# A state-space and channel-mix layer on one core: a reordered head and a tail with one store moved

**Profiler page.** How to read it: one execution, slowest core, us unless ns; L and a number is a source line. 1 busy time by engine, 2 the same in 40 slices (tenths; PEclk the granted TensorE clock), 3 DMA queues, 4 the chain that set the end, 5 groups by cost and what they waited for, 6 DMA issues and landing times.

```text
span 950.6 us, 15856 instructions
## 1 busy us (share of the span) xinstructions
PE 866.8 (91%) x5030; PEld 688.3 (72%) x5030; DVE 906.0 (95%) x989; ACT 846.4 (89%) x2058; POOL 891.1 (94%) x400
## 2 busy tenths in 40 slices
PE   8665688999999899999999899998999899999997
PEld 4345476867878687887868678786778768788885
DVE  4999999999999999999999999999999999999876
ACT  4586889999999899998999999998999999988865
POOL 3899999999999989999999989999999999999970
PEclk9878999999999999999999999999999999999999
DMA  7443555463544635454463634446354444535221
GB/s 217 153 167 127 199 199 190 149 237 140 184 159 180 239 147 185 181 176 159 178 241 149 224 147 170 166 178 246 148 185 180 177 163 173 201 144 191 102 88 44
DMA packets 49938, 163.60 MB, mean 172 GB/s; under 512 B 5248, under 2 KB 33152, under 8 KB 33600
## 3 DMA queue, kind: packets, MB, share of 16 engines
q1 hardware_dynamic: 48528, 161.27, 45.9%
q0 software_dynamic: 512, 1.31, 0.5%
q10 hardware_dynamic: 816, 0.02, 0.1%
HBM read 153.15 MB, written 9.44 MB: 171 GB/s over the span
## 4 chain that ended last, share of the span: by engine, by line
PE 48%; ACT 28%; DVE 14%; issue 9%; DMA 1%; SPq 0%; DVEq 0%; ACTq 0%
PE w_ps L1321 11%; PE y_ps L1312 10%; ACT da_ps L649 10%; PE w_ps L1345 6%; PE w_ps L1354 5%; PE w_ps L1357 5%; DVE da_ps L1027 4%; DVE hg L1043 3%; PE w_ps L1459 3%; DVE hg L1027 2%; PE w_ps L1363 2%; DVE hg L1034 2%; ACT xn_tok L588 2%; ACT h_tok L588 2%; ACT zs L710 1%
## 5 line engine op out<-in xcount | busy, mean ns | idle before, releaser
L539 POOL TENSOR_TENSOR dbx<-u,b_ring 128x1024 f32<-128x1024 f32 x255 | 599.0, 2378 | 8.5 <-DVE hg L1027 5.7
L649 ACT ACTIVATE da_ps<-delta,a_neg 128x512 f32<-128x512 f32 x512 | 340.5, 685 | 22.5 <-DVE hg L1034 7.1
L552 POOL TENSOR_TENSOR hg<-hg,c_ring 128x1024 f32<-128x1024 f32 x123 | 292.4, 2378 | 6.7 <-ACT carry L655 6.3
L1312 PE MATMUL y_ps<-ident,hg 128*128 128x128 f32 x2048 | 262.4, 278 | 10.7 <-POOL hg L552 10.7
L1312 PEld LDWEIGHTS y_ps<-ident,hg 128*128 128x128 f32 x2048 | 240.4, 144 | 37.4 <-issue 17.5
L1027 DVE TENSOR_TENSOR_SCAN da_ps<-da_ps,carry,dbx 128x512 f32<-128x512 f32 x201 | 247.5, 1273 | 2.9 <-ACT da_ps L649 2.9
L1027 DVE TENSOR_TENSOR_SCAN hg<-da_ps,carry,dbx 128x512 f32<-128x512 f32 x183 | 222.8, 1266 | 1.7 <-ACT carry L655 1.2
L1034 DVE TENSOR_TENSOR hg<-da_ps,c_ring 128x1024 f32<-128x1024 f32 x68 | 82.5, 1213 | 0.2
L1043 DVE TENSOR_TENSOR hg<-da_ps,c_ring 128x512 f32<-128x512 f32 x128 | 81.1, 676 | 0.0
L1027 DVE TENSOR_TENSOR_SCAN da_ps<-da_ps,dbx 128x512 f32<-128x512 f32 x64 | 75.6, 1213 | 3.0 <-ACT da_ps L649 2.9
L1321 PE MATMUL w_ps<-xnT_ring,w_in 128*128 128x512 f32 x120 | 61.7, 638 | 16.2 <-ACT xT L691 14.1
(11 more groups left out here) (207 smaller groups left out, 1341.9 us busy)
## 6 DMA issues: line engine op xcount, KB each, us to landing
c_ring<-bc_rows_dram SPq DMA_DIRECT2D x64, 1024.0 KB, 4.7
b_ring<-bc_rows_dram SPq DMA_DIRECT2D x63, 1024.0 KB, 6.7
xres<-in_L_attn_x_in_dram SPq DMA_DIRECT2D x16, 512.0 KB, 4.7
x_tok<-in_L_attn_x_in_dram SPq DMA_DIRECT2D x15, 512.0 KB, 6.0
out_dram<-r_out SPq DMA_DIRECT2D x15, 512.0 KB, 3.2
bc_rows_dram<-bc_rows SPq DMA_DIRECT2D x64, 16.0 KB, 5.5
w_in<-in_L_attn_W_in_dram SPq DMA_DIRECT2D x2, 256.0 KB, 4.3
x_tok<-in_L_attn_x_in_dram SPq DMA_DIRECT2D x2, 256.0 KB, 4.7
```

Of the source, the lines that this page charges most:

```text
L539: pool.tensor_tensor(dbx[:, n % X_RING, :, :], u[:, ip, :, :], b.to_broadcast([P, KH, LC]), ALU.mult).then_inc(s["dbx_done"], 1)
L552: pool.tensor_tensor(part, part, c_of(n).to_broadcast([P, KH, LC]), ALU.mult).then_inc(s["g_pool"], 1)
L649: act.activation(da_of(n, h), delta[:, ip, h, :], ACT.Exp, scale=a_neg[:, h, n:n + 1]).then_inc(s["da_ready"], 1)
L1312: last = pe.matmul(y_tok[:, b, h * P:(h + 1) * P], hg[:, n % H_RING, h, b * P:(b + 1) * P], ident[:, :], is_transpose=True, start=n == 0 a ...
```

**Starting point.**

| | before |
|---|---|
| median of 3 runs | 954.0 us |
| the profiled execution | 952.36 us |
| its span | 950.6 us |
| VectorE (DVE) busy | 906.0 us, 95% |
| GpSimd (POOL) busy | 891.1 us, 94% |
| TensorE (PE) busy | 866.8 us, 91% |
| ScalarE (ACT) busy | 846.4 us, 89% |
| chain that ended last | PE 48%, ACT 28%, DVE 14%, issue 9%, DMA 1% |
| a whole column: dbx (L539), times C (L552) on GpSimd | 2378 ns each |
| a half column: decay (L649), scan (L1027) | 685 ns, about 1250 ns |
| half a column times C on VectorE (L1043) | 676 ns |

**Computes.**

```python
def attn(x):                          # Mamba block, 16 states
    x_, z = split(x @ W_in)
    proj = x_ @ W_x                   # [dt | B | C]
    delta = softplus(proj[..., :D] @ W_dt + b_dt)
    dA  = exp(delta * A)              # A = -exp(A_log), per channel and state
    dBx = delta * x_ * B
    h_t = dA_t * h_(t-1) + dBx_t      # scan over the 2048 tokens
    y   = sum_n(h * C) + x_ * D_param
    y   = (y * silu(z)) @ W_out
    return layernorm(y + x) * ln_g + ln_b
def ffn(x):                           # RWKV channel mix, x_prev is the token before
    xr = mu_r * x + (1 - mu_r) * x_prev
    xk = mu_k * x + (1 - mu_k) * x_prev
    return sigmoid(xr @ W_r.T) * (relu(xk @ W_k.T) ** 2 @ W_v.T)
x = x + attn(layernorm(x))
x = x + ffn(layernorm(x))
```

**Change tried.** In the head, the order of PE becomes x0, column 0's B row, x1, column 1's B row, and only then the two remaining transposes of channel-mix weights. ACT copies column 0's B row and makes column 0's decays before it scales x0 and x1. DVE makes u0, then the norm of the second block, then u1; its scaling of W_k and W_v moves behind column 0's scans. In the tail, block 15's column 12 is multiplied by C on DVE instead of GpSimd. The products kact @ W_v of block 14 (late_v) leave step 15 and are done in close(), where two groups of idle-filling matmuls stood; the result goes through x_tok instead of r_out, and is finished on DVE behind the first half's mixes. The diff, without the list of semaphore names:

```diff
...
 HEAD_COLS = 2
 SPLITS = [[0, 2, 5, 6, 8, 11, 12, 14], [0, 2, 3, 5, 6, 8, 11, 12, 14]]
-LAST_SPLIT = [5, 6, 8, 9, 11]
+LAST_SPLIT = [5, 6, 8, 9, 11, 12]
 F32 = mybir.dt.float32
 ALU = mybir.AluOpType
...
 BANK = dict(x0=0, r1=2, r0=1, hT0=1, bc=2, dt1=0, k0=1, gT1=0, x1=0, gT0=0, hT1=1, v0=1, wo0=2, wo1=1, z1=2, k1=0,
             v1=2, dt0=2, xnT0=2, xnT1=0, z0=1)
-ACT_HEAD = dict(xnT0=2, xnT1=9, bc=9, sp0=9, sp1=10, rsq1=24, x1=25, col0=26, x0=28, col1=31)
-VEC_HEAD = dict(ffn0=2, second=6, u1=10, u0=21, small=25, ffn1=25, norm=30, ffn2=31)
-PE_HEAD = dict(xnT0=0, xnT1=0, ffn0=0, bc=4, dt0=5, dt1=6, x1=6, x0=7, ffn1=9, col0=9, col1=13, ffn2=13, z1=14, z0=15)
+ACT_HEAD = dict(xnT0=0, xnT1=0, bc=2, sp0=4, sp1=6, rsq1=7, col0=8, da0=9, x0=10, x1=12, col1=13)
+VEC_HEAD = dict(ffn0=2, second=4, small=5, u0=7, norm=8, u1=9)
+PE_HEAD = dict(xnT0=0, xnT1=0, ffn0=1, bc=2, dt0=3, dt1=4, x0=5, col0=6, x1=7, col1=8, ffn1=9, ffn2=10, z0=12, z1=13)
 ACT_TAIL = dict(prev=0, hT1=2, hT0=2, tanh=8, gT1=9, gT0=9, k1=11, sq20=12, sq21=13, rs2=14, k0=15, sum31=16,
                 late_prev=16, square=16, sum30=16, sum3_set=16, sq3=16, rs3=17, norm3=18, ev1=18, late_hT0=19,
                 late_hT1=19, ev0=22, late_k1=24, late_k0=27, late_square=27, late_tanh=31)
 VEC_TAIL = dict(mix1=2, mix0=2, gate=6, x21=15, x20=15, v1=17, v0=18, late_mix1=20, late_mix0=20)
 PE_TAIL = dict(hT0=0, hT1=0, r0=2, r1=2, gT0=3, gT1=3, wo0=4, wo1=4, k1=4, k0=5, xD=6, xa0=6, xa1=6, xo1=7, v0=7,
-               v1=7, late_hT1=9, xo0=9, late_hT0=9, late_k1=12, late_r0=12, late_k0=12, late_r1=13, late_v0=13,
-               late_v1=13)
-TAIL_BANK = dict(v1=2, v0=1, late_r1=1, hT0=0, k1=2, late_v0=0, late_hT1=0, gT1=1, r0=1, hT1=1, r1=0, late_k0=0, k0=0,
-                 late_hT0=2, wo0=1, late_k1=1, late_v1=1, late_r0=2, gT0=0, wo1=2)
+               v1=7, late_hT1=9, xo0=9, late_hT0=9, late_k1=12, late_r0=12, late_k0=12, late_r1=13)
+TAIL_BANK = dict(v1=2, v0=1, late_r1=1, hT0=0, k1=2, late_hT1=0, gT1=1, r0=1, hT1=1, r1=0, late_k0=0, k0=0,
+                 late_hT0=2, wo0=1, late_k1=1, late_r0=2, gT0=0, wo1=2)
 W_BANKS = 3
...
         out_ready = [sem(f"out_ready{v}") for v in range(2)]
         ln_nr = {ln: sem(f"ln{ln}_nr") for ln in nm}
         last_y = sem("last_y")
+        late_v_done, late_out = sem("late_v_done"), sem("late_out")
         (last_gated, last_turned, last_kept, last_wo, last_sq, last_lv2, last_rs2, last_g, last_x2, last_bn, last_mean,
          last_lv3, last_rs3, last_norm, last_hT, last_share, last_mix, last_k, last_r, last_relu, last_kact, last_tanh,
          last_v, last_gv, last_out) = [
...
         TAIL_UNITS = sorted(TAIL_BANK, key=PE_TAIL.get)
         MID = [unit for unit in UNITS if unit[:-1] in ("gT", "wo")]
         END = [unit for unit in UNITS if unit[:-1] in ("hT", "r", "k", "v")]
-        LATE = ["late_" + unit for unit in END]
+        LATE = ["late_" + unit for unit in END if unit[0] != "v"]
         PRE = [unit for unit in UNITS if unit not in MID + END]
         def at_start(t):
...
         WO_LAST = R_LAST = [da_ps[:, 2, :], work[0][:, :]]
         HT_LAST = [y_ps[:, v, :] for v in range(2)]
         V_LAST = [work[1 + v][:, :] for v in range(2)]
+        V_LATE = [V_LAST[0], K_LAST[1]]
         def v_block(v, b):
...
                     if start:
                         load_c(0, 1, True)
                 for mark, c in ended(t, end, late):
-                    for v in range(2):
-                        need_read(sp, t, f"{mark}v{v}")
-                    sp.dma_start(out_v[c], r_out[:, :, :]).then_inc(s["out_stored"], 16)
+                    if c < LAST - 1:
+                        for v in range(2):
+                            need_read(sp, t, f"{mark}v{v}")
+                        sp.dma_start(out_v[c], r_out[:, :, :]).then_inc(s["out_stored"], 16)
                     if late and c == LAST - 2:
                         sp.dma_start(xres[:, LAST % 2, :, :], x_v[LAST]).then_inc(s["xres_loaded"], 16)
                         need(sp, s["dbx_done"], NS * LAST + GN * (GROUPS - 1))
                         sp.dma_start(w_r_raw, halves(W_r)).then_inc(s["w_r_loaded"], 16)
             def close():
+                sp.wait_ge(late_out, 2)
+                sp.dma_start(out_v[LAST - 1], x_tok[:, :, :]).then_inc(s["out_stored"], 16)
                 sp.wait_ge(last_out[0], 1)
                 sp.dma_start(out_v[LAST][:, 0:2, :], r_out[:, 0:2, :]).then_inc(s["out_stored"], 16)
                 for j in range(2):
...
             act.dma_start(a_neg[:, :, :], halves(A_log)).then_inc(s["a_loaded"], 16)
             act.dma_start(d_par[:, :], column(D_param), allow_slow_non_contiguous=True).then_inc(s["a_loaded"], 16)
             act.preload_act_table_set(LN_EXP)
-            act.wait_ge(s["flags_done"], 1)
+            act.wait_ge(s["flags_done"], 2)
             def norm(dst, src, rs, nm, done):
...
             def exps(i, ip, n, h):
                 if i == 0 and n == 0:
-                    need_all_read(act, -1, [unit for unit in HEAD_UNITS if unit[0] != "z"])
+                    need_all_read(act, -1, ["dt0", "dt1"])
                     act.wait_ge(s["a_set"], 1)
+                elif i == 0 and n == 1:
+                    need_all_read(act, -1, ["x0", "x1"])
                 elif n == 0:
                     need_all_read(act, i - 1, ["dt0", "dt1"])
                 j, at = column_before(i, n, h)
...
                     act.activation(zs[:, to, 2 * m:2 * m + 2, :], by_block(bank(v, f"z{m}")), ACT.Tanh).then_inc(s[f"tanh{m}_done"], 1)
                 def tanh_r(mark, c):
-                    need(act, s["out_stored"], 16 * c)
+                    to = x_tok if mark else r_out
+                    if not mark:
+                        need(act, s["out_stored"], 16 * c)
                     for v in range(2):
                         need_ready(act, t, f"{mark}r{v}")
-                        act.activation(r_out[:, 2 * v:2 * v + 2, :], by_block(bank(t, f"{mark}r{v}")), ACT.Tanh,
+                        act.activation(to[:, 2 * v:2 * v + 2, :], by_block(bank(t, f"{mark}r{v}")), ACT.Tanh,
                                        scale=0.5).then_inc(read_sem(t, f"{mark}r{v}"), 1)
                 def at(stage):
...
                     ahead = column_at(t, par, n + 1, scan, pre, mid)
                     if half and scan and not ends(t) and n in split_of(t):
                         keep_split_carry(t, n)
-                    if ahead:
+                    if ahead and not start:
                         exps(*ahead, half)
                     if place == 0 and mid and not ends(t - 1):
                         for run in runs_of(whole_of(t - 1)):
...
                     if start and at("sp1"):
                         softplus(1)
                         act.preload_act_table_set(LN_EXP)
+                    if start and at("da0"):
+                        for h in range(KH):
+                            exps(0, nxt, 0, h)
                     if start and at("rsq1"):
                         first_rsqrt(1)
                     for m in range(2):
...
                 relu(0)
                 share(1, xk, omk, 0)
                 share(1, xr, omr, 1)
-                act.wait_ge(s["out_stored"], 16 * (NT - 1))
+                act.wait_ge(s["out_stored"], 16 * (NT - 2))
                 tanh(0)
                 relu(1)
                 tanh(1)
...
         @block.vector
         def _(dve):
-            dve.memset(kact[:, 0, :], 0.0).then_inc(s["warm_set"], 1)
+            dve.memset(kact[:, 0, :], 0.0).then_inc(s["flags_done"], 1)
             dve.memset(eps[:, :], EPS).then_inc(s["flags_done"], 1)
             for m in range(KH):
                 dve.memset(mixed[:, :, m, LC:LC + 1], 0.0).then_inc(mixed_prev[m], 1)
...
                         halve_w_z()
                     if start and at("second"):
                         first_moments(1)
-                    for m in range(3):
-                        if start and at(f"ffn{m}"):
-                            scale_ffn_weight(m)
+                    if start and at("ffn0"):
+                        scale_ffn_weight(0)
+                    if t == 0 and place == 0:
+                        scale_ffn_weight(1)
+                        scale_ffn_weight(2)
                     if start and at("norm"):
                         first_norm(1)
                     if start and at("small"):
...
                 def out_late(v):
-                    b = by_block(bank(LAST, f"late_v{v}"))
-                    part = r_out[:, 2 * v:2 * v + 2, :]
+                    b = by_block(V_LATE[v])
+                    part = x_tok[:, 2 * v:2 * v + 2, :]
                     need_read(dve, LAST, f"late_r{v}")
-                    need_ready(dve, LAST, f"late_v{v}")
+                    dve.wait_ge(late_v_done, v + 1)
                     dve.scalar_tensor_tensor(b, part, 1.0, b, ALU.add, ALU.mult).then_inc(s[f"gv{v}_done"], 1)
```

(31 more changed lines are left out.)

**Effect.** The kernel needs nearly the same time, 0.36% less.

The first series, ten runs of each kernel, gave a median of 949.18 us (947.09 to 953.21) for the changed kernel and 952.66 us (952.04 to 954.58) for the one before: a ratio of 0.9964, 95% interval 0.9952 to 0.9977, so about 3.4 us faster. A second series on another occasion, twelve runs of the changed kernel beside eighteen of the one before, gave 951.4 us against 953.2: 0.9976, 0.9962 to 0.9990. The profiled execution of the changed kernel took 947.09 us, the lowest of all; its span is 945.3 us against 950.6, so the two traces differ by more (5.3 us) than the medians do.

A forecast was written before the change was run, and what follows sets the result against it. The prediction took TensorE to bound the tail and GpSimd's run of dbx columns to pace the head's following columns, with every engine near 90% busy between. It summed 954.0 - 3.2 (tail) - 1.1 (head) = 949.7 us, range 947.4 to 951.9.

The forecast's parts named there:

- TensorE bounds y: Tail: TensorE's chain has no gap, late_v holds 3.50 us of it; removing it ends y's sum about 3.5 us sooner.
- GpSimd, relieved of column 12: Tail: GpSimd saves 2.35 us, later scans start 1.3 later; last product ends at 920.0, gate near 920.6 instead of 924.06.
- 3.46 were forecast: Tail: the forecast shift of the last gate's start, from 924.06 to near 920.6.
- the postponed output of block 14: In close: some 2.7 us meets a 2.27 us wait; second half's mix 0.5 us later, the end perhaps 0.2.
- B's row at 21.0, the scan at 23.9, GpSimd's run at 25.2: Head: these starts instead of 22.96, 26.86 and 26.30; GpSimd's run paces the following columns, so -1.1 us.
- The order of u1 and the norm: Head: second block's norm, 3.35 us beside GpSimd's first product, would run mostly clear of it, u1 done near 23.9.
- The slow case of the forecast: Norm still waits behind GpSimd, column 0 1 us later, VectorE 2 us more on tail's path: 957 us; slower had 0.05.
- a shift of the first column should pass through whole: Pipeline between head and tail: every engine near 90% busy, so the head's gain should reach the end undiminished.
- the head's 1.1 us: Head: forecast gain in total time from an earlier first scan and GpSimd's earlier run of dbx columns, -1.1 us.
- the tail's 3.2: Tail: forecast gain in total time from the earlier gate, after block 14's postponed output costs perhaps 0.2: -3.2 us.
- faster by more than 0.3%: Whole kernel: the outcome given chance 0.74, against 0.21 for within 0.3% and 0.05 for slower.

**Why the prediction was right, and where it was wrong.**

**The main cause.** The kernel is faster because block 14's value products (late_v) no longer stand on TensorE ahead of the last block's sum of y. The changed tail alone, on the old head, took 950.29 us against 952.82 (ratio 0.9971, 0.9962 to 0.9981), and a second series gave the ratio 0.9968; the whole change had 0.9964 and 0.9976 in its two series. From the square of block 13's activations to the last gate the traces have 73.12 us before and 69.99 to 70.00 in all four executions profiled with the whole new tail, and the gate to the end is 26.7 instead of 26.5.

**Forecast: TensorE bounds y, and late_v's sixteen matmuls, 3.50 us, can go.** Right. The chain of waits had TensorE without a gap there. With late_v moved but column 12 still on GpSimd, the gate came 2.33 us sooner; of the 1.17 us that are missing from 3.50, 0.79 were waits of TensorE for GpSimd. The other parts of the new tail (block 14's result kept elsewhere and finished later on VectorE) were not undone one by one; as the chain up to the gate was TensorE's alone for more than 20 us before the change, they had nothing to give there.

**Forecast: GpSimd, relieved of column 12, ends its last product at 920.0 on the clock of before, just in time; the gate at 920.6.** Nearly right: put on the clock of the trace before, which the changed kernel's trace led by 2.35 us at the square of block 13's activations, GpSimd ended at 920.02, and the gate began at 920.93. TensorE had to wait 0.21 us for GpSimd, and its half sum of column 15 took 0.64 us after that. The bound had changed hands: 3.13 us came where 3.46 were forecast. With nothing but column 12 put back on GpSimd, the gate came 0.80 us later. What the forecast did not see is that column 12 is only worth having once late_v is gone: alone, on the kernel before, it made the gate 1.20 us later, because VectorE's product holds a decay bank, and ScalarE's square and tanh, which late_v needs, come behind the decays.

**Forecast: the postponed output of block 14, 2.7 us, meets a wait of 2.27 us, delays the second half's mix by 0.5 and costs 0.2.** Right in the cost. VectorE ran it from 932.61 to 935.35, and the second half's mix followed at once at 935.27, 16.69 us behind the gate instead of 16.37: 0.32 later. The stretch from the gate to the end grew from 26.5 to 26.7 us.

**Forecast: in the head, B's row at 21.0, the scan at 23.9, GpSimd's run at 25.2, worth 1.1 us.** As a reading of the head this was right: 21.00, 23.82, 25.26, and column 2's scan 1.04 us sooner; in all four profiled kernels with the new head the step from the setup's copy of B and C to the next took 1.23 to 1.25 us less. The order of u1 and the norm mattered as forecast: the norm took 2.33 us instead of 3.35, since only one of its four operations met a GpSimd product. In the trace before, an operation of that norm took 0.41 us beside an idle GpSimd and up to 1.42 us when a product of GpSimd was running (shortest, median and longest of the four, in ns):

```profile
L973 DVE TENSOR_SCALAR xn_tok<-x_tok,gated,rs x4: 407/882/1424, 23.0 to 25.0; 128x256 f32<-128x256 f32 x4
```

The Trainium skill, in "SBUF — State Buffer", section "SBUF: two separate sides", says that GpSimd and a VectorE operation that uses both of VectorE's ports need the same port pair, and that whichever starts first holds it for its whole instruction; the trace agrees. The slow case of the forecast, 957 us, rested on the norm still waiting behind GpSimd, and it did not come.

**Forecast: "a shift of the first column should pass through whole", since every engine is near 90% busy in between.** This step failed; it carried the head's 1.1 us into the sum. The new head alone, on the old tail, took 952.4 us against 952.82, ratio 0.9998 (0.9986 to 1.0011). Over all runs, 22 of the whole change average 950.30 us and 17 of the tail alone 950.37. From the spread of the runs, an estimate: the first comparison gives the head a gain of 0.1 us with a standard error of 0.56, the second 0.1 with 0.50, and the two together leave room for at most some 0.8. So a gain of 1.1 us is not there, and a smaller one is neither shown nor excluded.

What did change is the spread: 947.1 to 953.9 us with the new head and the new tail, 949.0 to 952.3 with the old head (standard deviations 2.1 and 1.0); with the old tail, 949.95 to 955.84 in ten runs against 951.63 to 955.25 in 47 (1.7 and 0.9). In the 22 executions of the whole change the time goes with TensorE's mean granted clock: seven had 0.966 and took 951.69 to 953.86, two had 0.968 and took 951.22 and 953.21, one had 0.969 and took 949.85, nine had 0.971 and took 948.7 to 951.1, and three had 0.974 to 0.976 and took 947.1 to 947.2. In the 17 runs of the old head with the new tail, none was at 0.966, and the clock orders the times less clearly there (0.973 took 949.0 to 951.39, 0.969 took 949.81 to 951.13).

A profiled execution of the whole change (949.16 us) shows one place where a lead went: the gain of 1.23 us in step 0 was a loss of 1.1 us, against its own start, by step 2. There TensorE, after waiting 2.8 us for ScalarE's norm, ran its transposes at half the clock (0.50 granted at 145 to 150 us, 0.98 before), 1.94 us for what took 1.06. It was 0.42 us ahead before the transposes and 1.11 behind after them. That the lower clock took the lead is shown for that place alone. The reading that an earlier start moves the work against these changes of the clock, so that it wins in some executions and loses in others, fits the spread but is not shown, and none of the executions at 0.966 was profiled. Nor do the profiles by themselves say that the gain is always lost: from the setup's copy of B and C to the square of block 13's activations the four with the old head took 836.24 to 836.77 us, and the four with the new one 833.80, 835.68, 836.12 and 836.25.

**The sum.** Forecast 949.7 us, from 954.0 - 3.2 - 1.1. The first series measured 949.18 and the second 951.4, both inside the range of 947.4 to 951.9, but the closeness of the first is partly luck, by two errors that cancel: the three runs at hand had the kernel before at 954.0, and its later medians were 952.66 to 953.2. Against those, the tail's 3.2 would have given 949.5 to 950.0 and the head's 1.1 is what was counted too much. Whether the kernel is faster by more than 0.3%, as the forecast thought likely, stays open: the two series gave 0.36% and 0.24%. The difference of the two profiled spans, 5.3 us, would have misled too: 2.9 of it is the tail, and of the 2.35 ahead of it, 1.4 came behind step 4, where nothing was changed.

**What to carry to other kernels.**

Before moving work off an engine at the end of a kernel, follow the chain back: matmuls that nothing in the tail needs are worth their full length only until the next engine binds, so work out when that engine ends (here GpSimd, which came to bind and cost 0.33 of the 3.46 us forecast) and relieve it in the same step, since alone that relief can cost. A gain of 0.1% at the start of a long pipeline is not a gain until many runs of that part alone show it; compare means and spreads, and test each part of a change by itself. In a trace, measure a stretch from a mark near the change, not from time zero.

**What the runs showed of the hardware.**

TensorE's clock makes a difference of 2 us before the tenth microsecond, with the same instructions. These are the first weight products of the kernel before, and of the kernel with the new head alone, where that part is unchanged:

```profile
5.10 0.66 PE L1258 MATMUL w_ps<-ident,w_in 128*128 128x128 f32 x4
6.51 1.99 PE L1272 MATMUL w_ps<-c_ring 128*128 128x256 f32 x8 [0.75 <-ACT c_ring L627]
```

```profile
5.10 1.06 PE L1265 MATMUL w_ps<-ident,w_in 128*128 128x128 f32 x4
6.91 3.78 PE L1279 MATMUL w_ps<-c_ring 128*128 128x256 f32 x8 [0.75 <-ACT c_ring L627]
```

The eight passes take 3.78 instead of 1.99 us, nearly twice as long, as at the lower of the two clock levels, and everything behind them is 1.98 us late, though the granted clock is printed as 1.00 for 5 to 10 us in both. The printed figure says nothing there, as both stretches begin ahead of the first record of the clock: the full clock is on record from 5.2 us in the first trace and from 10.6 us in the second. Of the eight executions profiled here, three began so (the full clock on record from 10.6 to 11.2 us, the copy of B and C at 16.57 us), and five as the kernel before (from 4.5 to 6.5 us, the copy at 14.38 to 14.83). The Trainium skill, in "TensorE: Matmul & The Clock Gate", section "Part 1: The HAM clock gate", says that the hardware's watch on activity is not tied to the start of the kernel, so that the point at which the clock rises varies from run to run; these eight executions agree.

The second surprise is how far two executions can drift apart in the kernel's middle, where nothing was changed: between steps 4 and 7 the changed kernel's trace gained 1.6 us on the one of before. The clock goes with it. The stretch from step 6's copy of B and C to step 7's took 56.0 to 56.1 us in three of the eight profiled executions (the kernel before, the one with only column 12 moved, and the changed kernel with column 12 back on GpSimd), and their granted clock at 425 to 430 us was 0.66 to 0.73. In the five others, with the old head or the new, it took 54.8 us, and the clock was 1.00. First the kernel before, then the changed one:

```profile
425.00:430.00 5.00, 4.95 (x37) 4.50 (x38) 4.92 (x6) 4.03 (x8) 5.00 (x3) 0.66 0.86 280
```

```profile
425.00:430.00 5.00, 4.38 (x29) 2.15 (x28) 5.00 (x7) 3.34 (x8) 5.00 (x3) 1.00 0.97 320
```

One such fall of the clock thus goes with 1.2 us, more than the whole head was to give. The executions of the whole change differed by up to 6.8 us (947.09 to 953.86), while the stretch from block 13's square to the last gate was the same within 0.01 us in the four profiled executions with the whole new tail.
